# Four slots for x, and one loop of four passes in place of a straight program

### What does this kernel compute?

```python
# embeddings: (2048, 27, 128) float32
i, j = np.triu_indices(27, k=1)
interactions = jnp.einsum('bfd,bgd->bfg', embeddings, embeddings)
out = jnp.concatenate([embeddings.reshape(2048, -1), interactions[:, i, j]], axis=1)
```

### Which lines change?

TensorE, VectorE and ScalarE each run one loop of four passes. A pass takes four tiles: the transposes of its first tile, then for each tile the products with the transposes of the next tile of the same pass between them, then the turn of these four tiles. The counts that the waits compare with are worked out from the pass's number, and start values are added to four semaphores so that the first pass needs no special case. x has four slots in place of 11; after the first four loads and two stores, each load is followed by a store of the tile loaded two before it. The first tile's transposes wait for the whole tile. The pairs have one buffer in place of two.

```diff
-        tile_x = [sb(f"tile_x{s}", [P, feats, dim]) for s in range(slots)]
+        tile_x = [sb(f"tile_x{s}", [P, feats, dim]) for s in range(SUPER)]
 ...
-        pairs = [sb(f"pairs{s}", [P, GROUP, n_pairs]) for s in range(2)]
+        pairs = sb("pairs", [P, GROUP, n_pairs])
 ...
-        def tr_fill(t, u):
-
-            turns = (t - 1) // SUPER if u >= 2 else (t - 2) // SUPER
-            return units * (t + max(0, turns)) + u
-
-        def turn_fill(s, u):
-            last = s == supers - 1
-            return units * (tiles + s if last else SUPER * (s + 1) + 1 + s) + (0 if last else 2) + u
-
-        def wait_fill_copied(eng, fill):
-            eng.wait_ge(tr_copied[fill % 2], 2 * (fill // 2 + 1))
+
+        pairs_free = sem("pairs_free")
+        pairs_stored = sem("pairs_stored")
+
+
+        def fill_at(m, u):
+            return units * m + u
+
+        def wait_fill_copied(eng, i, fill):
+            eng.wait_ge(tr_copied[fill % 2], fills * i + 2 * (fill // 2 + 2))
 ...
             def load(t):
-                sp.dma_start(tile_x[t % slots][:], rows(x, t)).then_inc(x_loaded[t % slots], 16)
+                sp.dma_start(tile_x[t % SUPER][:], rows(x, t)).then_inc(x_loaded[t % SUPER], 16)
 
             def store(t):
                 if t == 0:
-                    for h in range(2):
-                        sp.wait_ge(first_half[h], 16)
-                else:
-                    sp.wait_ge(x_loaded[t % slots], 16 * (t // slots) + (0 if t % slots == 0 else 16))
+                    sp.wait_ge(first_half, 16)
+                sp.wait_ge(x_loaded[t % SUPER], 16 * (t // SUPER + 1))
                 dst = rows(out, t)[:, 0:flat].rearrange("p (f d) -> p f d", f=feats)
-                sp.dma_start(dst, tile_x[t % slots][:]).then_inc(x_stored[t % slots], 16)
-
-            for h in range(2):
+                sp.dma_start(dst, tile_x[t % SUPER][:]).then_inc(x_stored[t % SUPER], 16)
+
+            for h, landed in enumerate((first_half, x_loaded[0])):
                 f0, f1 = half_cut[h], half_cut[h + 1]
-                sp.dma_start(tile_x[0][:, f0:f1, :], x[0:P, f0:f1, :]).then_inc(first_half[h], 16)
-            for t in range(1, slots):
+                sp.dma_start(tile_x[0][:, f0:f1, :], x[0:P, f0:f1, :]).then_inc(landed, 16)
+            for t in range(1, SUPER):
                 load(t)
-            for t in range(late):
-                store(t)
-            for t in range(slots, tiles):
-                before = t - slots
-                sp.wait_ge(tr_filled, tr_fill(before, units - 1) + 1)
-                sp.wait_ge(x_stored[before], 16)
+            store(0)
+            store(1)
+            for t in range(SUPER, tiles):
+                before = t - SUPER
+                sp.wait_ge(tr_filled, fills * (before // SUPER) + fill_at(before % SUPER, units - 1) + 1)
+                sp.wait_ge(x_stored[t % SUPER], 16 * (t // SUPER))
                 load(t)
-            for t in range(late, tiles):
-                store(t)
-            for s in range(min(2, supers)):
-                sp.wait_ge(pairs_stored[s], 16 * ((supers - s + 1) // 2))
-            for s in range(slots):
-                sp.wait_ge(x_stored[s], 16 * ((tiles - s + slots - 1) // slots))
+                store(before + 2)
+            store(tiles - 2)
+            store(tiles - 1)
+            sp.wait_ge(pairs_stored, 16 * supers)
+            for s in range(SUPER):
+                sp.wait_ge(x_stored[s], 16 * supers)
 ...
         @block.gpsimd
         def _(pool):
+            for s in range(2):
+                pool.sem_inc(tr_copied[s], 2)
+            pool.sem_inc(gram_filled, 2 * gram_units)
+            pool.sem_inc(pairs_free, 1)
             nc.gpsimd.memset(ident[:], 0.0).then_inc(ident_zero, 1)
             pool.wait_ge(ident_zero, 1)
             nc.gpsimd.affine_select(out=ident[:], in_=ident[:], compare_op=ALU.not_equal, fill=1.0, base=0,
                                     pattern=[[-1, P]], channel_multiplier=1).then_inc(consts_ready, 1)
-            for s in range(supers):
+            for i in range(supers):
                 for u in (units - 2, units - 1):
-                    wait_fill_copied(pool, turn_fill(s, u))
-                dst = out[bass.ds(s * P * SUPER, P * SUPER)].rearrange("(t b) n -> t b n", b=GROUP)
-                pool.dma_start(dst[:, :, flat:flat + n_pairs], pairs[s % 2][:]).then_inc(pairs_stored[s % 2], 16)
+                    wait_fill_copied(pool, i, fill_at(SUPER, u))
+                dst = out[bass.ds(i * P * SUPER, P * SUPER)].rearrange("(t b) n -> t b n", b=GROUP)
+                pool.dma_start(dst[:, :, flat:flat + n_pairs], pairs[:]).then_inc(pairs_stored, 16)
+                if i + 1 < supers:
+                    pool.wait_ge(pairs_stored, 16 * (i + 1))
+                    pool.sem_inc(pairs_free, 1)
 ...
-            def wait_x(t, u):
-                if t == 0:
-                    pe.wait_ge(first_half[u // 2], 16)
-                elif u == 0:
-                    pe.wait_ge(x_loaded[t % slots], 16 * (t // slots) + (0 if t % slots == 0 else 16))
-
-            def wait_slot_free(fill):
-                if fill >= 2:
-                    wait_fill_copied(pe, fill - 2)
-
-            def transpose_unit(t, u):
-                fill = tr_fill(t, u)
-                wait_x(t, u)
-                wait_slot_free(fill)
+            def wait_slot_free(i, fill):
+
+                pe.wait_ge(tr_copied[fill % 2], fills * i + 2 * (fill // 2 + 1))
+
+            def transpose_unit(i, m, u):
+                fill = fill_at(m, u)
+                if u == 0:
+                    if m == 0:
+                        pe.wait_ge(first_half, 16)
+                    pe.wait_ge(x_loaded[m], 16 * i + 16)
+                wait_slot_free(i, fill)
                 for half, (f0, f1) in enumerate(halves(u)):
 ...
-            def gram_products(t, u):
+            def gram_products(i, m, u):
                 if u == 0:
                     for v in (units - 2, units - 1):
-                        wait_fill_copied(pe, tr_fill(t, v))
-                if t > 0:
-                    pe.wait_ge(gram_copied[u], t)
+                        wait_fill_copied(pe, i, fill_at(m, v))
+                pe.wait_ge(gram_copied[u], SUPER * i + m + 1)
 ...
-            def turn(s):
+            def turn(i):
                 for u in range(gram_units):
-                    pe.wait_ge(gram_copied[u], SUPER * (s + 1))
-                for u in range(units):
-                    fill = turn_fill(s, u)
-                    wait_slot_free(fill)
+                    pe.wait_ge(gram_copied[u], SUPER * i + SUPER + 1)
+                for u in range(units):
+                    fill = fill_at(SUPER, u)
+                    wait_slot_free(i, fill)
 ...
             pe.wait_ge(consts_ready, 1)
-            pe.wait_ge(gap_zeroed, 2)
-            for u in range(units):
-                transpose_unit(0, u)
-            for t in range(tiles):
-                for u in range(gram_units):
-                    if t + 1 < tiles:
-                        for v in (2 * u, 2 * u + 1):
-                            transpose_unit(t + 1, v)
-                    if u == 0 and t > 0 and t % SUPER == 0:
-                        turn(t // SUPER - 1)
-                    gram_products(t, u)
-            turn(supers - 1)
+            with pe.Fori(0, supers) as i:
+                for u in range(units):
+                    transpose_unit(i, 0, u)
+                for m in range(SUPER):
+                    for u in range(gram_units):
+                        if m + 1 < SUPER:
+                            for v in (2 * u, 2 * u + 1):
+                                transpose_unit(i, m + 1, v)
+                        gram_products(i, m, u)
+                turn(i)
 ...
-            def copy_transposes(t, u):
-                fill = tr_fill(t, u)
-                if u == 0 and t >= 2:
-                    eng.wait_ge(gram_filled, gram_units * (t - 1))
-                eng.wait_ge(tr_filled, fill + 1)
+            def copy_transposes(i, m, u):
+                fill = fill_at(m, u)
+                if u == 0:
+
+                    eng.wait_ge(gram_filled, gram_units * SUPER * i + gram_units * (m + 1))
 ...
-                eng.wait_ge(gram_filled, gram_units * t + u + 1)
-                t0 = (t % SUPER) * groups + u * gram_unit
+                eng.wait_ge(gram_filled, gram_units * SUPER * i + gram_units * (m + 2) + u + 1)
+                t0 = (m % SUPER) * groups + u * gram_unit
 ...
-            def copy_turn(s):
-                to = pairs[s % 2].rearrange("p (h b) n -> p h b n", h=GROUP // HALF)
-                if s >= 2:
-                    eng.wait_ge(pairs_stored[s % 2], 16 * (s // 2))
-                for u in range(units):
-                    fill = turn_fill(s, u)
-                    eng.wait_ge(tr_filled, fill + 1)
+            def copy_turn(i):
+                to = pairs.rearrange("p (h b) n -> p h b n", h=GROUP // HALF)
```

(77 more changed lines are left out.)

### Where does the old version spend its time?

How to read it: one execution, slowest core, us unless ns; L and a number is a source line. 1 busy time by engine, 2 the same in 40 slices (tenths; PEclk the granted TensorE clock), 3 DMA queues, 4 the chain that set the end, 5 groups by cost and what they waited for, 6 DMA issues and landing times.

```text
span 154.2 us, 5655 instructions
## 1 busy us (share of the span) xinstructions
PE 127.6 (83%) x2584; PEld 117.5 (76%) x2584; DVE 73.6 (48%) x178; ACT 70.1 (45%) x153; POOL 3.7 (2%) x10
## 2 busy tenths in 40 slices
PE   0399999869979995989979998999899989853850
PEld 0398999859869985979869897988789979753840
DVE  4044746444654663455455563646356373740320
ACT  3045366427471565345562654554633737332310
POOL 1000000000002000000001000000001000000010
PEclk9999999999999999999999999999999999998576
DMA  5999999999999999999999999999999999998305
GB/s 151 445 416 445 417 438 410 441 410 431 420 420 373 401 430 394 421 416 424 423 427 423 419 416 429 420 423 420 413 420 424 409 394 417 427 410 355 146 25 187
DMA packets 5543, 59.85 MB, mean 388 GB/s; under 512 B 592, under 2 KB 592, under 8 KB 1552
## 3 DMA queue, kind: packets, MB, share of 16 engines
q1 hardware_dynamic: 4752, 56.63, 88.3%
q0 software_dynamic: 768, 2.88, 4.8%
HBM read 28.31 MB, written 31.19 MB: 386 GB/s over the span
## 4 chain that ended last, share of the span: by engine, by line
PE 73%; issue 9%; DMA 7%; ACT 5%; DVE 2%; SPq 1%; POOLq 0%; DVEq 0%
PE gram_ps L170 36%; PE tr_ps L156 29%; PE tr_ps L183 9%; DMA tile_x<-in_x_dram 7%; ACT gram L222 2%; DVE pairs L239 2%; ACT gram L217 1%; ACT xT L208 1%; SPq L109 1%; POOLq L42 0%; DVEq L42 0%; DVEq L232 0%; POOLq L81 0%
## 5 line engine op out<-in xcount | busy, mean ns | idle before, releaser
L170 PE MATMUL gram_ps<-xT 128*53 128x52 f32 x2048 | 59.0, 214 | 7.6 <-issue 7.5
L170 PEld LDWEIGHTS gram_ps<-xT 128*53 128x53 f32 x2048 | 54.0, 129 | 13.6 <-issue 11.3
L156 PE MATMUL tr_ps<-ident,tile_x 128*128 128x128 f32 x432 | 56.9, 285 | 8.8 <-DMA tile_x<-in_x_dram 6.5
L156 PEld LDWEIGHTS tr_ps<-ident,tile_x 128*128 128x128 f32 x432 | 49.2, 146 | 11.1 <-issue 9.0
L208 ACT COPY xT<-tr_ps 128x512 f32<-128x512 f32 x64 | 39.2, 638 | 37.5 <-PE tr_ps L156 37.0
L208 DVE COPY xT<-tr_ps 128x384 f32<-128x384 f32 x64 | 34.4, 557 | 38.7 <-PE tr_ps L156 36.5
L217 ACT COPY gram<-gram_ps 117x416 f32<-117x416 f32 x16 | 8.1, 506 | 29.0 <-PE gram_ps L170 29.0
L183 PE MATMUL tr_ps<-ident,gram 117*128 117x117 f32 x104 | 15.7, 314 | 4.4 <-ACT xT L208 2.2
L217 DVE COPY gram<-gram_ps 117x416 f32<-117x416 f32 x16 | 9.5, 592 | 20.6 <-PE gram_ps L170 20.6
L222 DVE COPY gram<-gram_ps 26x416 f32<-26x416 f32 x32 | 18.7, 584 | 0.8
L183 PEld LDWEIGHTS tr_ps<-ident,gram 117*128 117x128 f32 x104 | 14.3, 212 | 5.8 <-issue 4.6
(11 more groups left out here) (1 smaller groups left out, 0.1 us busy)
## 6 DMA issues: line engine op xcount, KB each, us to landing
out_dram<-tile_x SPq DMA_DIRECT2D x16, 1728.0 KB, 47.8
tile_x<-in_x_dram SPq DMA_DIRECT2D x15, 1728.0 KB, 23.6
out_dram<-pairs POOLq DMA_DIRECT2D x4, 702.0 KB, 13.5
tile_x<-in_x_dram SPq DMA_DIRECT2D x1, 896.0 KB, 5.4
tile_x<-in_x_dram SPq DMA_DIRECT2D x1, 832.0 KB, 6.9
```

The costliest lines, as they stand in the source:

```text
L156: last = nc.tensor.transpose(tr_ps[fill % 2][:, half, f - f0, :], tile_x[t % slots][:, f, :], ident[:])
L170: last = nc.tensor.matmul(gram_ps[u][HALF_ROW * h:HALF_ROW * h + half_rows, q, 0:half_cols], two.rearrange("p b f -> p (b f)")[:, 1:HALF * ...
```

### How long did it take before?

| what | before |
|---|---|
| time, median of 3 (lowest to highest) | 155.64 us (154.71 to 156.78) |
| the profiled execution's own time | 156.05 us |
| its span, first to last instruction | 154.2 us |
| granted TensorE clock, mean | 0.970 |
| busy: TensorE matmuls, weight loads | 127.6 us (83%), 117.5 us (76%) |
| busy: VectorE, ScalarE | 73.6 us (48%), 70.1 us (45%) |
| DMA: bytes moved, rate over the span | 59.85 MB, 388 GB/s |
| a tile of x, loaded or stored; pairs of four tiles, stored | 1728 KB; 702 KB |
| chain that ended last | PE 73%, issue 9%, DMA 7%, ACT 5%, DVE 2% |

### What was predicted before the run?

TensorE was taken to bound the kernel's middle, with DMA as full beside it. 155.6 us plus 12 for three seams at 4.0 and 1.5 for the clock gave 169, lowered to 167 for shrinking stalls; range 160 to 174.

### Faster or slower?

The edit cost 2.8% of the run time.

The kernel became slower by 4.4 us: 159.84 us (median of 4, 159.43 to 160.89) against 155.39 us for the kernel before (median of 4: the three executions given above and one more). The ratio is 1.0285 with a 95% interval of 1.0196 to 1.0374.

The account below looks back on a forecast made before the run.

Parts of the forecast that it names:

- the turns' waits at three seams, less what turns in the middle waited: At each pass's end the turn waits 1.7 us for copies to gram, less 0.9 us idle at a middle turn before.
- the turn takes longer alone: At each of three seams the turn, with nothing to fill waits for PSUM slots, takes an estimated 0.7 us more.
- the next pass's first transposes alone: After each of three seams the first transposes run alone: three waits of 0.17 us, 0.5 us more.
- the jump back to the head of the loop: At each of three seams TensorE's jump costs 2 us, placed between unexplained stalls of 1.38 and 2.76 us.
- lower clock: Idle at the seams may bring TensorE's clock down, taken at even odds: 1.5 us in all.
- stalls with no shown cause: Stalls inside the straight program may shrink a little, taking the sum from 169 to 167 us.
- Four slots for x should not bind: Per pass, transfers of 14.9 MB take 36 us at 415 GB/s, under some 38 us of TensorE.
- The way to the other side: Free jump, unexplained stalls gone and paying the seams' 6 us: 155 us; chances given were faster 0.04, same 0.09.

### Why was the prediction right in direction and wrong in size?

The forecast was 167 us (160 to 174), slower; measured were 159.84 us, slower by 4.4 us, and just under the range.

**The main cause of the 4.4 us.** The ends of the passes make TensorE wait, it starts later, and x reaches it late at the end; fewer stalls and less busy time give back a part. Between the two profiled executions, whose spans differ by 4.1 us, the terms are these. A seam is the end of a pass, where the turn (the transposes of gram) waits for the last products and nothing else fills TensorE.

| term | forecast, us | from the traces, us |
|---|---|---|
| the turns' waits at three seams, less what turns in the middle waited | +2.4 | +2.7 |
| the turn takes longer alone | +2.1 | 0 |
| the next pass's first transposes alone | +1.5 | +2.5, behind table loads |
| the jump back to the head of the loop | +6 | 0 |
| lower clock | +1.5 | -1.5 in TensorE's busy time (127.6 to 126.1) |
| stalls with no shown cause | -2 | -1.9 (9.6 to 7.7) |
| later start, since the first tile is waited for whole | not priced | +1.4 |
| four slots: wait for the last tile of x | not priced | +1.1 |
| sum | +11.5 | +4.3 |

Taking one term away does not give it back in full, since two paths end together. The first is that of the transfers: with four slots each load waits for the store of the tile four back, the last tile of x lands at 137.26 us, and TensorE, which has waited 1.1 us for it, then has its last pieces of work to do. The straight program of before with nothing but the four slots and their order of transfers took 162.9 us, against 155.64. The second is TensorE's own path. Loading ScalarE's table once instead of in each pass took 0.8 us of wait out of each seam and gained nothing while the stores were whole (160.38 us): TensorE waited 4.0 us for x after the start in place of 1.1. With half of each store left out, so that TensorE waited for x at the start alone, the loop took 159.81 us (ratio to before 1.0188, against 1.0285 for the change), at a lower clock that cost 2.9 us of busy time. With half stores and one table load together it took 154.05 us, at the busy time of the change. So either step alone gained 1% or nothing, and both together 5.8 us. Which part of the first limit is the number of slots and which is the order in the queue was not tried.

**The jump back, priced at 2 us a seam, 6 us in all: wrong, and the largest failing term.** The first transposes of the next pass start in the moment the turn ends. I had read the stalls of the straight program as a price for a jump; they are waits for new instructions. In the traces of all eight kernels each such stall ends 1.2 to 1.6 us after a block of 16 KB has landed on the instruction queue; no run changed that supply by itself. The loop brings 5 blocks, 0.08 MB in place of 0.33, the last of them at 52.84 us; it stalled for 7.7 us in its first pass and not in a later one. The same order of work written out as a straight program took 170.85 us, so the loop is worth 11 us: that program had 14.1 us of such stalls, and at a lower clock 133.1 us of busy time against 126.1.

The Trainium skill, page "Runtime: NRT & Kernel Launch", section "Instruction fetch mechanics", gives TensorE room for 2048 instructions, which a pass of 646 matmuls with their weight loads fits into; the trace agrees, with no stall from the second pass on. The same section of the Trainium skill says that "Branching breaks sequential prefetch" and gives that as a reason to unroll. Here the unrolled form was 11 us slower, and the measurement decides.

**The rest of the seam: right in the wait, wrong in the other terms.** Of a wait of 1.7 us for the copies to gram, 1.69 was measured. The turn was to take 0.7 us longer alone; in the loop it took 1.72 + 0.17 + 1.76 = 3.65 us in the second seam, as in the middle before. Only the first seam's took longer, 4.46 us, where the mean clock over 36 to 52 us was 0.79. The first transposes were to lose 0.5 us; they lost 0.81, behind a table load of 1.28 us that ScalarE repeats in every pass and that I had not seen coming. In the loop a seam thus costs 1.69 + 0.17 + 0.81 - 0.9 = 1.8 us and not 4.0. The lower clock priced at 1.5 us did not add up: it fell at the first seam, was 1.00 through passes 2 and 3, and the end ran at 0.95 (137 to 159 us), where the kernel before had 0.88 and 0.67 (130 to 145 and 145 to 155 us). In the straight program, where there is no jump, the seams and the later start cost 14.2 us (169.86 against 155.64), because there they bring longer stalls (14.0 us, 9.6 before) and a lower clock (0.933 against 0.970), with 132.0 us of busy time against 127.6.

**"Four slots for x should not bind": wrong.** I set 36 us of transfers a pass against 38 us of TensorE. The 36 was right: in the loop the loads of the last tiles of passes 2, 3 and 4 were issued at 50.25, 85.67 and 122.16 us, 35.4 and 36.5 us apart.

```profile
50.25 0.34 SPq L95 DMA_DIRECT2D tile_x<-in_x_dram  x1
...
85.67 0.34 SPq L95 DMA_DIRECT2D tile_x<-in_x_dram  x1
...
122.16 0.34 SPq L95 DMA_DIRECT2D tile_x<-in_x_dram  x1
```

The 38 was wrong already for the kernel before. Its turns in the middle began at 44.19, 78.22 and 111.29 us, 34.0 and 33.1 us apart. 38 is near a quarter of the whole 155.6 us (38.9), and so still had the start and the end of the program in it.

```profile
78.22 1.72 PE L183 MATMUL tr_ps<-ident,gram 117*128 117x117 f32 x13 [0.72 <-ACT xT L208]
...
111.29 1.72 PE L183 MATMUL tr_ps<-ident,gram 117*128 117x117 f32 x13 [0.73 <-ACT xT L208]
```

In the loop a pass of TensorE takes 33.1 us, so it gains on the transfers by some 3 us a pass and meets them at the last tile. In the straight form with seams a pass takes 39.4 us, and there the slots add nothing that can be seen (170.85 against 169.86 us, both with a ratio of 1.0961). The two errors hang together: TensorE came out faster than the sum had it, and so a limit that would have stayed hidden behind the forecast showed itself.

**The way to the other side** was that the jump costs nothing and the stalls go, so that they pay for the seams, for 155 us. The jump did cost nothing. But against the kernel before only 1.9 us of stalls went, since the first pass alone still had 7.7; and the later start, the table loads and the four slots were not in that sum either.

### What carries over to other kernels?

When a change makes the bounding engine's work cheaper and its buffers fewer at once, price both paths to the end separately, and take the later one; a comparison of averages per pass has to use the pass as it will be, without the start and the end of the program. Stalls without a shown cause in a long straight program can be waits for instructions: look whether each ends soon after a block on the instruction queue has landed. They are then a reason to try a loop, not a price to put on its jump. In a loop look for work that is repeated with no need, such as a table load, and judge its removal only once the other limit is out of the way: here it gained nothing with whole stores and at least 4.4 us with half stores (154.28, the slowest, against 158.65, the fastest), of which 3.0 us was a higher clock.

### What did the runs show of the hardware?

- A loop of 646 matmuls and their weight loads a pass ran without one unexplained stall from its second pass on, and its jump had no cost that the trace shows. Written out, the same work had stalls of up to 2.8 us, the three longest (2.71 to 2.80 us) in the runs of 192 small products at the ends of passes, with no transposes between.
- These stalls end 1.2 to 1.6 us after a block of 16 KB has landed on the instruction queue, in all 51 cases in eight traces. In the kernel after, each block took 0.88 to 1.02 us. The longest stall, 3.13 us, was in the first pass of its loop.
- The table load that stands in this loop is repeated in each pass although one function is used throughout: 1283 ns four times, and the copy behind it starts at once (ScalarE's timeline, kernel after). Loaded ahead of the loop it ran once.

```profile
86.02 1.28 ACT L206 ACT_TABLE_LOAD   x1 [0.22 <-issue]
87.31 1.19 ACT L206 COPY xT<-tr_ps 128x512 f32<-128x512 f32 x2
```

  The Trainium skill, page "ScalarE: Activation LUTs", section "What ACT_TABLE_LOAD costs", has the same 1283 ns; the 1380 ns of draining that it adds for a switch to a different set is not to be seen here, where one function is reloaded.
- The granted clock fell to the lower of its two levels, 1.2 GHz, for a few microseconds after some seams and not after others. With half stores its mean was 0.57 from 80 to 84 us (0.50 from 80.5 to 83.5), behind 192 products in a row and a wait of 1.69 us; in passes 2 and 3 of the changed kernel the same products and the same wait were followed by 1.00. What decides it these runs do not show.
